# Second attention's outputs turned among the row scores, groups written out, experts' first loads moved ahead

**Profile.** One profiled execution on the slowest core, in us unless ns is written; L12 is line 12 of the kernel. 1 busy time (PEld: TensorE's weight loads), 2 busy tenths in 40 slices (PEclk: granted clock), 3 DMA queues, 4 the chain that ended last, 5 costly groups with the idle time before them and its releaser, 6 DMA issues. The chain is left out here.

```text
span 3519.1 us, 72292 instructions
## 1 busy us (share of the span) xinstructions
PE 3046.5 (87%) x26775; PEld 1802.1 (51%) x26775; DVE 2587.9 (74%) x3710; ACT 1977.9 (56%) x3299; POOL 626.2 (18%) x954
## 2 busy tenths in 40 slices
PE   5988999954988889998999999999699999999977
PEld 3555555521333333443434344444288888888865
DVE  5888888868867788888888888888156555556547
ACT  2444444420867788887888888888632222223224
POOL 1222222221222320000000000000132233332300
PEclk9999999975989999998999999999799999999989
DMA  2222222233222212222220222200221221111159
GB/s 77 72 84 84 82 82 83 76 96 62 48 48 50 36 18 50 50 49 50 49 36 21 49 50 50 48 20 20 87 80 33 65 73 63 65 41 34 47 170 325
DMA packets 252773, 230.79 MB, mean 66 GB/s; under 512 B 60924, under 2 KB 235132, under 8 KB 252156
## 3 DMA queue, kind: packets, MB, share of 16 engines
q1 hardware_dynamic: 236040, 192.39, 21.2%
q0 software_dynamic: 16384, 33.64, 3.0%
HBM read 124.28 MB, written 101.06 MB: 64 GB/s over the span
## 5 line engine op out<-in xcount | busy, mean ns | idle before, releaser
L1527 ACT ACTIVATE at_ex<-at_so,keep_exp_scale 128x512 f32<-128x512 f32 (+1 forms) x2304 | 1340.2, 676 | 366.7 <-PE at_so L1414 185.6
L1554 DVE TENSOR_REDUCE at_best<-at_p 128x2 f32<-128x1024 f32 (+3 forms) x1280 | 1296.3, 1061 | 276.2 <-PE at_p L1395 192.8
L1414 PE MATMUL at_so<-at_qs,at_ks 50*128 50x512 f16 (+3 forms) x2560 | 770.3, 364 | 42.6 <-ACT at_ex L1527 25.0
L1395 PE MATMUL at_p<-at_ks,at_qs 48*128 48x512 f16 (+3 forms) x2560 | 729.4, 369 | 69.8 <-DVE at_best L1554 62.6
L1468 PE MATMUL at_so<-at_ex,at_vs 128*32 128x256 f32 (+2 forms) x9216 | 723.6, 398 | 49.3 <-DVE at_yout L1577 44.2
L1824 ACT ACTIVATE e_hh<-e_hb,e_b1now 128x512 fp32r<-128x512 f32 x256 | 174.4, 689 | 579.6 <-PE e_hb L1759 533.0
L1414 PEld LDWEIGHTS at_so<-at_qs,at_ks 50*128 50x128 f16 x2560 | 206.8, 94 | 525.8 <-ACT at_ex L1527 364.3
L1709 POOL DMA_INDIRECT e_xg<-s_xn,e_token x128 | 143.2, 1118 | 1574.4 <-DVE e_token L1854 1429.8
L1468 PEld LDWEIGHTS at_so<-at_ex,at_vs 128*32 128x32 f32 x9216 | 206.4, 112 | 271.1 <-issue 153.0
L1789 PE MATMUL e_ob<-e_w2h,e_hh 128*128 128x256 f32 x1024 | 297.8, 291 | 21.6 <-DVE e_og L1892 15.1
L1790 PE MATMUL e_ob<-e_w2l,e_hh 128*128 128x256 f32 x1024 | 293.1, 286 | 0.0
(11 more groups left out here) (213 smaller groups left out, 4318.5 us busy)
## 6 DMA issues: line engine op xcount, KB each, us to landing
s_v<-a_v SPq DMA_DIRECT2D x64, 256.0 KB, 3.1
s_qk<-a_part SPq DMA_DIRECT2D x128, 128.0 KB, 2.3
at_vs<-s_v SPq DMA_DIRECT2D x32, 512.0 KB
s_eo<-at_empty SPq DMA_DIRECT2D x16, 1024.0 KB
e_w<-w SPq DMA_DIRECT2D x16, 1024.0 KB
f_rows<-s_eo SPq DMA_DIRECT2D x32, 512.0 KB, 8.5
at_qs<-s_qk SPq DMA_DIRECT2D x96, 128.0 KB
at_ks<-s_qk SPq DMA_DIRECT2D x96, 128.0 KB
```

Of the source, the lines that this page charges most:

```text
L1395: last = pe.matmul(out, qs[rows, buf, p, qt * P:(qt + 1) * P], ks[rows, buf, p, ch * SEG:ch * SEG + w], start=True, stop=ch != qc)
L1414: last = pe.matmul(so[:, v % NST, at:at + w], ks[rows, r, p, kt * P:(kt + 1) * P], qs[rows, r, p, q0:q0 + w], start=True, stop=not diag)
L1527: ev.done(act.activation(ex[:, v % NE, 0:width], so[:, v % NST, 0:width], ACT.Exp, scale=keep["exp_scale"][:, 0:1]), "ex")
L1554: last = dve.tensor_reduce(best[:, row:row + PAIRS * TT + 1:PAIRS * TT, ch], p1[:, at % NP1, :, to:to + w], AX, ALU.max)
```

**Timings so far.**

| quantity | value |
|---|---|
| median of 3 runs | 3524.45 us |
| profiled execution | 3520.93 us, span 3519.1 us |
| PE busy | 3046.5 us (87%) |
| DVE busy | 2587.9 us (74%) |
| ACT busy | 1977.9 us (56%) |
| POOL busy | 626.2 us (18%) |
| exponentials at_ex, x2304 | 1340.2 us, mean 676 ns |
| row maxima at_best, x1280 | 1296.3 us, mean 1061 ns |
| value products, x9216 | 723.6 us, mean 398 ns |

**Task.**

```python
    att = jnp.einsum('bhtd,bhsd->bhts', q, k) * scale
    att = jnp.where(causal[None, None], att, -jnp.inf)
    att = jax.nn.softmax(att, axis=-1)
    y = jnp.einsum('bhts,bhsd->bhtd', att, v)
    ...
    h = jax.nn.relu(jnp.einsum("ecd,edh->ech", disp, w1) + b1[:, None, :])
    out = jnp.einsum("ech,ehd->ecd", h, w2) + b2[:, None, :]
    ...
    x = x + s * g
```

**Modification.** Each chunk's turned outputs become an item of the row-score stream: TensorE turns `osb` into a bank of `p1`, and VectorE normalises from there. `osb` and `rden` have two buffers. A chunk's next value products wait only for the copy of `ob`; that copy stands after the four exponentials of the next step. A value product of a chunk's last step is issued in one part. The loop over groups is written out. The experts' constants, weights and first table are loaded in the last attention group, the first token gathers are started at its end, and the first split of the weights is divided around the split of the tokens.

```diff
+class FirstLoads:
+
+
+    def __init__(self, nc, ctx, io, dram):
+        def sb(name, shape, dt=F32):
+            return ctx.enter_context(nc.sbuf_tensor("e_" + name, shape, dt))
+
+        HC = HID // P
+        self.ident = sb("ident", [P, P])
+        self.b1 = sb("b1", [P, E, HC])
+        self.b2 = sb("b2", [P, E, D])
+        self.w1 = sb("w1", [P, 2, DC, HID])
+        self.w2 = sb("w2", [P, 2, HC, D])
+        self.table = sb("table", [P, 2, CAP // P], I32)
+        self.token = sb("token", [P, 2, CAP // P], I32)
+        self.xg = sb("xg", [P, 2, TT, D])
...
+    def load_table(self, sp, i, u):
+        src = self.dram["table"][bass.ds((2 * i + u) * CAP, CAP), :].rearrange("(p c) o -> p (c o)", p=P)
+        self.pev.done(sp.dma_start(self.table[:, u], src), f"t{u}")
+
+    def load_weights(self, sp, i, u):
+        e = bass.ds(2 * i + u, 1)
+        self.pev.done(sp.dma_start(self.w1[:, u], self.io["w1"][e].rearrange("o (k p) h -> p (o k) h", p=P)), f"w{u}")
+        self.pev.done(sp.dma_start(self.w2[:, u], self.io["w2"][e].rearrange("o (k p) d -> p (o k) d", p=P)), f"w{u}")
+
+    def load_all(self, sp):
+        self.load_table(sp, 0, 0)
+        for out, in_ in ((self.ident[:], self.io["c_ident"]), (self.b1[:], self.io["b1T"]),
+                         (self.b2[:], self.io["b2"].partition_broadcast(P))):
+            sp.dma_start(out, in_).then_inc(self.consts, 16)
+        self.load_weights(sp, 0, 0)
+        self.load_table(sp, 0, 1)
+        self.load_weights(sp, 0, 1)
+
+
+    def name(self, dve, u):
+        self.xev.done(dve.tensor_scalar(self.token[:, u], self.table[:, u], T - 1, None, ALU.bitwise_and), "named")
+
+    def gather(self, pool, u, q):
+        for t in range(TT):
+            c = q * TT + t
+            pool.indirect_dma_start(
+                out=self.xg[:, q % 2, t, :], out_offset=None, in_=self.dram["xn1"],
+                in_offset=bass.IndirectOffsetOnAxis(ap=self.token[:, u, c:c + 1], axis=0)
+            ).then_inc(self.pev.sem[f"g{q % 2}"], 16)
...
-        osb = sb("osb", [P, SEG])
-        rden = sb("rden", [P, TT, G])
+        osb = sb("osb", [P, 2, SEG])
+        rden = sb("rden", [P, 2, TT, G])
...
+        TURNED = 4
+        turnings = [(2 * (ends[qc] + 1) + TURNED, 0, qc) for qc in range(SPB)]
+        turnings = sorted((h - 2 * NS, 1, qc) if h >= 2 * NS else (h, back, qc) for h, back, qc in turnings)
...
+        for h, back, qc in turnings:
+            k = min(k for k, u in enumerate(slots(run)) if u >= h)
+            run = run[:k] + [("o", back, qc)] + run[k:]
+        earliest = {("o", back, qc): h for h, back, qc in turnings}
+        slot_of = [int(u) for u in np.maximum.accumulate([max(u, earliest.get(x[:3], 0)) for u, x in zip(slots(run), run)])]
+        kept = [k for k, x in enumerate(run) if x[0] == "o" or x[1] == 0]
+        tail, tail_slot = [run[k] for k in kept], [slot_of[k] for k in kept]
...
+        def outputs_at(g, qc):
+            back = 1 if ("o", 1, qc) in run else 0
+            if g + back == NGROUPS:
+                return g, LEAD + len(tail) + 1
+            items = run if g + back + 1 < NGROUPS else tail
+            return g + back, LEAD + items.index(("o", back, qc)) + 1
+
+
+
+        def parts_of(x):
+            tiles = steps[x][1]
             if len(tiles) == 2:
                 return [[(kt, at, SEG - w, w)] for kt, at, w in tiles]
             kt, at, w = tiles[0]
-            return [[(kt, at + i * (w // 2), SEG - w + i * (w // 2), w // 2)] for i in range(2)]
-
-
-        TURNED = 4
-        places, at = [], 0
-        for x in range(NS):
-            f = max(e for e in starts if e <= x)
-            for i in range(2):
-                at = max(2 * x + 3 + i, 2 * f + TURNED + 1 + 2 * (2 * (x - f) + i) // 3)
-                places.append(((x, i), at))
+            n = 1 if x in ends else 2
+            return [[(kt, at + i * (w // n), SEG - w + i * (w // n), w // n)] for i in range(n)]
+
+        places = [((x, i), 2 * x + 3 + i) for x in range(NS) for i in range(len(parts_of(x)))]
 
         def parts_at(h):
-            return [(x, 0) for x, at in places if at == h], [(x, 1) for x, at in places if at == h + 2 * NS]
-
-        def turns_at(h):
-            return [(qc, c) for qc in range(SPB) for c in range(2) if 2 * (ends[qc] + 1) + TURNED == h + c * 2 * NS]
-
-        counts = dict(s1=2 * RUN, mx=RUN, neg=SPB, mstep=SPB, m_in=G * PART * SPB, st=NV, ex=NV, pv=NS, oc=SPB, ot=SPB,
-                      norm=SPB, y_out0=SPB // 2, y_out1=SPB // 2, rden=SPB)
+            return [x for x, at in places if at == h + 2 * NS], [x for x, at in places if at == h]
+
+        counts = dict(s1=2 * RUN, mx=RUN, neg=SPB, mstep=SPB, m_in=G * PART * SPB, st=NV, ex=NV, pv=NS, oc=SPB,
+                      y_out0=SPB // 2, y_out1=SPB // 2, rden=SPB)
...
-        LOOPED = (NGROUPS - 2) // NBUF
-
         def groups(e, body):
 
-            body(0, 0, 0, True, True)
-            with e.Fori(0, LOOPED) as i:
-                for k in range(NBUF):
-                    body(i * NBUF + (1 + k), (1 + k) % NBUF, i + (2 + k) // NBUF, False, True)
-            for g in range(1 + LOOPED * NBUF, NGROUPS):
-                body(g, g % NBUF, (g + 1) // NBUF, False, g + 1 < NGROUPS)
+            for g in range(NGROUPS):
+                body(g, g % NBUF, (g + 1) // NBUF, g == 0, g + 1 < NGROUPS)
...
-                    ev.wait(sp, "norm", g, qc + 1)
+                    ev.wait(sp, "mx", *outputs_at(g, qc))
...
+                    if not more:
+                        sp.wait_ge(scattered, 16 * TOPK * NT)
+                        soon.load_all(sp)
                     output(g, 0)
...
+                pool.wait_ge(soon.xev.sem["named"], 1)
+                for q in range(2):
+                    soon.gather(pool, 0, q)
...
+                def turn_outputs(g, n, items, k):
+                    _, back, qc = items[k] if k < len(items) else ("o", 0, SPB - 1)
+                    at = n + k
+                    ev.wait(pe, "mx", g, at + 1 - NP1)
+                    if back > g:
+                        last = pe.transpose(p1[:, at % NP1, 0, 0:P], ident[:], ident[:])
+                    else:
+                        ev.wait(pe, "oc", g - back, qc + 1)
+                        for t in range(TT):
+                            cols = slice(t * P, (t + 1) * P)
+                            last = pe.transpose(p1[:, at % NP1, 0, cols], osb[:, qc % 2, cols], ident[:])
+                    last.then_inc(ev.sem["s1"], 2)
...
                         if x in starts:
-                            ev.wait(pe, "norm", g, qc)
-                    for kt, at, q0, w in parts_of(steps[x])[i]:
+                            ev.wait(pe, "oc", g, qc)
+                    parts = parts_of(x)
+                    for kt, at, q0, w in parts[i]:
                         for h in range(G):
                             last = pe.matmul(ob[h * HW:(h + 1) * HW, q0:q0 + w], vs[:, r, kt, h * HW:(h + 1) * HW],
                                              ex[:, (G * x + h) % NE, at:at + w], start=(kt == 0 and i == 0),
-                                             stop=(x in ends and i == 1), skip_group_check=True)
-                    if i == 1:
+                                             stop=(x in ends), skip_group_check=True)
+                    if i == len(parts) - 1:
...
-                def turn(g, qc):
-                    ev.wait(pe, "oc", g, qc + 1)
-                    for t in range(TT):
-                        last = pe.transpose(ob[:, t * P:(t + 1) * P], osb[:, t * P:(t + 1) * P], ident[:])
-                    ev.done(last, "ot")
-
 
                 def behind(g, r, h, first):
-                    own, carried = parts_at(h)
-                    for qc, c in turns_at(h):
-                        if not (c and first):
-                            turn(g - c, qc)
-                    for x, _ in [] if first else carried:
+                    carried, own = parts_at(h)
+                    for x in [] if first else carried:
                         values(g - 1, (r - 1) % NBUF, *x)
-                    for x, _ in own:
+                    for x in own:
...
                 def out_copy(g, qc):
                     ev.wait(act, "pv", g, ends[qc] + 1)
-                    ev.done(act.activation(osb[:], ob, ACT.Copy), "oc")
+                    if g > 0 or qc >= 2:
+                        it, n = outputs_at(g, qc - 2) if qc >= 2 else outputs_at(g - 1, qc + 2)
+                        ev.wait(act, "s1", it, 2 * n)
+                    ev.done(act.activation(osb[:, qc % 2], ob, ACT.Copy), "oc")
...
-                            if h == 2 and s - 2 in ends:
-                                out_copy(g, ends.index(s - 2))
-                            if h == 2 and s == 1 and not first:
-                                out_copy(g - 1, SPB - 1)
+                        if s - 1 in ends:
+                            out_copy(g, ends.index(s - 1))
```

(126 more changed lines are left out.)

**Effect.** Faster: a run takes 4.0% less time than it did.

The changed kernel takes 3388.36 us (median of 4 runs, 3376.25 to 3399.69) against 3528.86 us before in the same comparison: ratio 0.9598, 95% interval 0.9555 to 0.9642, so about 141 us less. The prediction's 3461 us and its range of 3430 to 3500 us both lie above that.

What follows compares the result with a forecast made beforehand. The bound was the coupled chain scores, exponential, values, so idle ScalarE time is lost. Savings of 32 (groups) + 14 (loop) + 17 (expert border) = 63 us gave 3461 us, range 3430 to 3500.

Steps and rivals of the forecast that it cites:

- An idle stretch of ScalarE is lost time: Second attention: the coupled chain scores, exponential, values was taken as the bound; ScalarE idles about 14 us per group.
- I credit 2 us per group: Attention groups, mostly where a query chunk begins: less ScalarE idleness, including shorter last sums, about 32 us over 16 groups.
- With outputs turned in a row-score bank, the accumulator is free after its copy: Chunk starts: value products need no longer be held back until turned outputs leave their bank; part of the 32 us.
- the row of 2.67 us of waiting: ScalarE waits of 2.67, 0.71 and 1.24 us, placed after the second chunk's copy, cited for products caught up in bursts.
- The copy now stands earlier, where ScalarE may wait: Output copy at chunk ends: ScalarE may wait for the last sums; no separate size given.
- The loop, 14 us: Group loop edges: ScalarE waited 4.21 us at the first return against about 0.5 ordinarily; four edges give about 14 us.
- The border to the experts, 17 us: From last attention copy to first hidden activation: 30 us, about 12 remaining with early loads, giving back 17 us.
- The stated way to a slower kernel: 64 turnings each cost 1.2 us of new waiting, bubbles give nothing: about 3570 us; chance of slower 0.04.

**Why the prediction was right on the side and wrong on the size.**

**The main cause.** Most of the gain lies in the attention groups, at the places where one chunk of queries ends and the next begins. In the kernel before TensorE waited there for the outputs to be normalised (1.24 us at the first chunk's end, with the next scores behind that wait in its order): it was busy 2.31 of 4 us, and its granted clock was 0.50 in the next slice. After the change it is busy 3.46 of 4 us at the same place, and the clock stays at 1.00. Over the whole attention the mean granted clock rose from 0.94 to 0.99.

The largest part comes from two moves that have to fit together: the outputs are turned as an item of the row-score stream, in a bank of the row scores, and ScalarE copies them early enough that TensorE finds them ready. Starting from the kernel before with only the loop written out (0.9925 of the time before), the pair with the early loads and one-part last sums gives 0.9697, which is 80 us, or about 65 us without the 15 us of the loads. The value products at their new places, which use the accumulator as soon as it is copied, then give 0.9598, another 35 us.

Neither move pays where the other doesn't fit it. With the copy at its old place and the turning at its new one the kernel takes 0.9968, and TensorE waits 47.3 us for the copies. Put half a step later, behind the late copy, the turning gives 0.9797, with 2.7 us of such waits. With the copy and the last sums as changed and the turning at its old place and bank (loop written out) it is 1.0042, with seven groups in a row at 102.40 us and clock 0.92. Which of the turning's novelties counts more, the bank, the place ahead of the scores or the second buffers, was not separated.

**"An idle stretch of ScalarE is lost time."** Right as a bound, but it left out what follows. The prediction had no term for the clock. A group of the kernel before took 96.70 us at clock 1.00 and 98.95 us at 0.97, and after the change 92.86 us at 1.00. About a third of a group's gain is therefore clock, the rest waits. By the Trainium skill's "TensorE: Matmul & The Clock Gate", section "HAM oscillation — how this bites in real kernels", the extra time is half of the throttled time. The trace has less: a clock of 0.97 over 98.95 us is about 6 us at half rate (an estimate), and the full-clock group was 2.25 us shorter, where half would be 3; the measurement decides.

**"I credit 2 us per group."** This is the step that failed, by its size. The 2 us stood for the freed accumulator, the earlier copy and the shorter last sums together, and were not worked out from anything. Measured are 6.0 us in a usual group (98.9 to 92.9 us). The places of the value products, the one part that rests on a free accumulator, are worth about 35 us in all (17 to 53 us by the two intervals), which is near the 32 us credited. For the turning's move together with the earlier copy, about 65 us, the sum had no term of its own. The last sums in two parts again gave 0.9619 against 0.9598, within the intervals. The early groups, while GpSimd scatters, went from 118.4, 109.2 and 110.6 us to 100.9, 98.1 and 100.3 us; part of that is the loop's entry and first return.

**"With outputs turned in a row-score bank, the accumulator is free after its copy."** Right for one part and not for the larger one. Putting the held-back places back, with all else as changed, cost 0.010, the 35 us above. With the products at those old places, making the first of them wait for the normalised outputs again changed nothing (0.9707 against 0.9697), because by then the outputs were already normalised. So it is not the free accumulator that brings the other 65 us, but when copy and turning come in the engines' orders. The prediction also put the row of 2.67 us of waiting behind the second chunk's copy; it stands behind the first chunk's.

**"The copy now stands earlier, where ScalarE may wait."** It hardly did: from 1000 to 2340 us ScalarE waited 0.4 us in all for last sums at the copy. The earlier copy is instead a condition of the gain, since with the turning at its new place three exponentials of delay cost 96 us.

**The loop, 14 us.** Too small. Writing out the loop alone took 0.9925 of the time (18 to 35 us less), and putting it back into the changed kernel cost about 46 us (27 to 65). The prediction took the wait at an edge (4.21 us) and not what it sets off: TensorE was busy 0.35 of 4 us, and then ran at half clock for some 12 us.

**The border to the experts, 17 us.** Right in mechanism and nearly in size: from the last attention copy to the first hidden activation it was 30.4 us and is 15.0 us, a gain of 15.4.

**The stated way to a slower kernel** (turnings holding one of the two row-score banks) happened only where ScalarE's copy was put back to its later place: then TensorE waited 47.3 us for copies and VectorE 42.7 us for turned outputs. The changed kernel's early copy avoids it.

Added up: the border gives 15.4 us of the 141, the loop 26 us (measured on the kernel before) to 46 us (on the changed one), and the other 80 to 100 us are the chunk ends, where 32 had been credited.

**What to carry to other kernels.**

Where TensorE is nearly full, look for the few microseconds in each period where it starts few products, and read the granted clock in the slices behind them: the wait's price is the wait and the slow stretch after it. When work is moved between engines that run in order, ask of each item whether its input is ready when the engine arrives; an early producer and an early consumer pay together. An early consumer alone stands and waits, and with the item placed behind the late producer part of the gain came back. Estimate a loop edge in the same way, from the slices behind it and not from the wait alone.

**What was not expected of the hardware.**

- The first return of a loop whose body holds some 3,500 of TensorE's matrix instructions left TensorE busy 0.35 us of 4, and the clock at 0.50 to 0.54 in the next three slices of 4 us. In the changed kernel with the loop put back one edge made ScalarE wait 9.45 us while GpSimd was scattering.
- The clock's fall can repeat from group to group: 102.40 us at 0.92 in seven groups in a row with the early copy and one-part last sums alone. But it need not: in the kernel before, 14 instructions and 2.3 us of busy time in 4 us were followed by a slice at 0.50 in the groups of 98.9 us and by none in the group of 96.70 us, and with the loop written out alone the undisturbed groups varied from 96.5 to 100.5 us.
- The same products cut into 32 more matrix instructions in a group (1178 against 1146) took no more time: 92.87 us, against 92.86 us.
